# Gated cross-attention with a ternary feed-forward: queries made a step earlier, VectorE's side work placed ahead of the reciprocal

### What is the reference?

```python
# attention; q = layernorm(x), k = v = ctx
energy = einsum('nqhd,nkhd->nhqk', q, k)
energy = where(mask == 0, -1e20, energy)
attn = softmax(energy / sqrt(128), axis=3)
out = einsum('nhql,nlhd->nqhd', attn, v).reshape(N, 128, 128)
x = x + tanh(g_xattn) * (out @ w_out.T + b_out)

# feed-forward, hidden width 512
def bitlinear(x, w_latent):
    scale = clip(mean(abs(w_latent), axis=1, keepdims=True), 1e-5, None)
    tern = clip(round(w_latent / scale), -1, 1)
    return x @ (tern * scale).T
z = layernorm(x)
h = bitlinear(z, w_fc) + gate * (z @ v.T @ fast_b.T @ u.T)
r = maximum(h, 0)
x = x + tanh(g_ffn) * bitlinear(r * r, w_proj)
```

### What was edited?

Three things are moved; no arithmetic is added or left out.

- The queries of a batch are normalized seven steps ahead rather than six. In the steps that transpose queries (every fourth, but for step 1) TensorE does it ahead of the values product rather than behind the denominators, and ScalarE copies them out before it normalizes the next batch and before it copies the maxima.
- On VectorE the pieces of the ternary weights come ahead of the reciprocal of their step rather than behind the product `on`.
- The feed-forward's statistics and normalized rows of the first group go tile by tile into steps 20 to 29, and the statistics of the second group into steps 25 to 29 with the variance in step 30, all ahead of the reciprocal. The normalized rows of the second group go into step 32 rather than 33, behind `on`. GpSimd's reciprocal deviations follow the variances, in steps 25 and 31 rather than 29 and 32.

```diff
--- before.py
+++ after.py
@@ -41,9 +41,9 @@
-STATS_AHEAD, Q_AHEAD, BIAS_AHEAD = 12, 6, 3
+STATS_AHEAD, Q_AHEAD, BIAS_AHEAD = 12, 7, 3
 EARLY_STATS = {0: (8, 9), 1: (10, 11), 2: (12, 13, 14)}
-EARLY_Q = {0: (4, 5, 6)}
+EARLY_Q = {0: (4, 5, 6), 1: (7,), 2: (8, 9)}
@@ -54,6 +54,11 @@
 SUM_FC, SCALES_FC, COMPARE_FC, SUM_PROJ, SCALES_PROJ, COMPARE_PROJ = 9, 10, (11, 13, 14, 15), 17, 18, (19, 21)
 ROUND_FC, SCALE_FC, TURN_FC = (17, 18, 19), 22, 23
 ROUND_PROJ, SCALE_PROJ, TURN_PROJ = (22, 23, 24), 26, 27
+
+
+GROUP_STATS = (((20, 0), (20, 1), (22, 2), (22, 3)), ((25, 0), (27, 1), (28, 2), (29, 3)))
+GROUP_VARIANCE = (24, 30)
+GROUP_ROWS = ((26, 0), (27, 1), (28, 2), (29, 3))
 EXP_LATE, VALUES_LATE, PROJECT_LATE = 1, 2, 3
 LAST_STEP = B - 1 + PROJECT_LATE
@@ -300,6 +305,10 @@
             return (i + 3) // TG if i % TG == 1 and (i + 3) // TG < NG else None
+        def queries_late(i):
+
+            return queries_of(i) is not None and i == 1
+
         def tiles(n):
             return X[:, bass.ds(TG * n, TG)]
@@ -500,10 +509,8 @@
                     rounding(ROUND_FC.index(i), s_compared, HB, 0, t_fc, d_fc, w_fc_n)
                 if i in ROUND_PROJ:
                     rounding(ROUND_PROJ.index(i), s_compared, HB + 2, 1, t_proj, d_proj, w_proj_n)
-                if i == B - 3:
-                    group_deviation(0)
-                if i == B:
-                    group_deviation(1)
+                if i - 1 in GROUP_VARIANCE:
+                    group_deviation(GROUP_VARIANCE.index(i - 1))
             with pool.Fori(2, NG) as n:
                 pool.wait_ge(s_fvar, n + 1)
@@ -619,6 +626,8 @@
                     scale_proj()
                 if i == TURN_PROJ:
                     w_proj()
+                if queries_of(i) is not None and not queries_late(i):
+                    transposed_queries(queries_of(i))
                 for b in q_of(i):
                     queries(b)
                 if keys_of(i) is not None:
@@ -627,7 +636,7 @@
                     act.wait_ge(s_maxT, i + 1)
                     wait(act, s_ST, HALVES * (i - 1))
                     nc.scalar.activation(nmaxT[i % 2][:], pMaxT, ACT.Copy).then_inc(s_nmaxT, 1)
-                if queries_of(i) is not None:
+                if queries_late(i):
                     transposed_queries(queries_of(i))
             def normalized(n, bank):
@@ -765,6 +774,42 @@
                 nc.vector.tensor_reduce(nmax[b % 2][:, g, 0:GH],
                                         pMaxima[g][:, 0:GK].rearrange("p (j v k) -> p v j k", j=NJ, k=KJ),
                                         AX.XY, ALU.max, negate=True).then_inc(s_smax, 1)
+
+            def group_stats(n, tiles_=range(TG)):
+                wait(dve, s_x1, TG * n + tiles_[-1] + 1)
+                for t in tiles_:
+                    last = nc.vector.bn_stats(fstats[:, t], tiles(n)[:, t])
+                if tiles_[-1] == TG - 1:
+                    last.then_inc(s_fstats, 1)
+
+            def group_variance(n):
+
+                for t in range(TG):
+                    last = nc.vector.bn_aggr(fmv[:, t], fstats[:, t])
+                last.then_inc(s_faggr, 1)
+                dve.wait_ge(s_faggr, n + 1)
+                nc.vector.tensor_scalar(fveps[:], fmv[:, :, 1], EPS, None, ALU.add).then_inc(s_fvar, 1)
+
+            def group_norm(n, tiles_=range(TG)):
+                dve.wait_ge(s_frstd, n + 1)
+                wait(dve, s_fT, n)
+                for t in tiles_:
+                    last = nc.vector.tensor_scalar(xn[:, t], tiles(n)[:, t], fmv[:, t, 0:1], frstd[:, t:t + 1],
+                                                   ALU.subtract, ALU.mult)
+                if tiles_[-1] == TG - 1:
+                    last.then_inc(s_xn, 1)
+
+            def group_pieces(i):
+                for n in range(2):
+                    for at, t in GROUP_STATS[n]:
+                        if i == at:
+                            group_stats(n, range(t, t + 1))
+                    if i == GROUP_VARIANCE[n]:
+                        dve.wait_ge(s_fstats, n + 1)
+                        group_variance(n)
+                for at, t in GROUP_ROWS:
+                    if i == at:
+                        group_norm(0, range(t, t + 1))
             def step(i):
                 if batch(i):
@@ -790,6 +835,8 @@
                     b = i - PROJECT_LATE
                     dve.wait_ge(s_xb, b + 1)
                     nc.vector.tensor_tensor(X[:, b], proj(i), X[:, b], ALU.add).then_inc(s_x1, 1)
+                group_pieces(i)
+                weights(i)
                 if batch(i - VALUES_LATE):
                     b = i - VALUES_LATE
                     dve.wait_ge(s_av, b + 1)
@@ -798,28 +845,6 @@
                     dve.wait_ge(s_rden, b + 1)
                     wait(dve, s_proj, b)
                     nc.vector.tensor_tensor(on[:], pAV[:, 0:SQ], rden[:], ALU.mult).then_inc(s_on, 1)
-
-            def group_stats(n):
-                wait(dve, s_x1, TG * (n + 1))
-                for t in range(TG):
-                    last = nc.vector.bn_stats(fstats[:, t], tiles(n)[:, t])
-                last.then_inc(s_fstats, 1)
-
-            def group_variance(n):
-
-                for t in range(TG):
-                    last = nc.vector.bn_aggr(fmv[:, t], fstats[:, t])
-                last.then_inc(s_faggr, 1)
-                dve.wait_ge(s_faggr, n + 1)
-                nc.vector.tensor_scalar(fveps[:], fmv[:, :, 1], EPS, None, ALU.add).then_inc(s_fvar, 1)
-
-            def group_norm(n):
-                dve.wait_ge(s_frstd, n + 1)
-                wait(dve, s_fT, n)
-                for t in range(TG):
-                    last = nc.vector.tensor_scalar(xn[:, t], tiles(n)[:, t], fmv[:, t, 0:1], frstd[:, t:t + 1],
-                                                   ALU.subtract, ALU.mult)
-                last.then_inc(s_xn, 1)
             def squares(n, ahead):
@@ -904,20 +929,9 @@
                     fill_queries(0, (0, 1))
                 if i == 4:
                     fill_queries(0, (2, 3))
-                weights(i)
                 if i == TURN_FC:
                     fc_weights()
-                if i == B - 4:
-                    group_stats(0)
-                    dve.wait_ge(s_fstats, 1)
-                    group_variance(0)
-                if i == B - 2:
-                    group_norm(0)
                 if i == B:
-                    group_stats(1)
-                    dve.wait_ge(s_fstats, 2)
-                    group_variance(1)
-                if i == B + 1:
                     group_norm(1)
             def group(n, ahead):
@@ -1120,12 +1134,15 @@
                 if keys_of(i) is not None:
                     pe.wait_ge(s_smax, GROUPS * i + MAX_PLACE[2])
                     transposed_keys(keys_of(i))
+                if queries_of(i) is not None and not queries_late(i):
+                    pe.wait_ge(s_smax, GROUPS * i + MAX_PLACE[2])
+                    transposed_queries(queries_of(i))
                 if batch(i - VALUES_LATE):
                     values(i - VALUES_LATE)
                     denominators(i - VALUES_LATE)
-                if batch(i) and (i in SMALL_STEPS + (TURN_FC, TURN_PROJ) or queries_of(i) is not None):
+                if batch(i) and (i in SMALL_STEPS + (TURN_FC, TURN_PROJ) or queries_late(i)):
                     pe.wait_ge(s_smax, GROUPS * i + MAX_PLACE[2])
-                if queries_of(i) is not None:
+                if queries_late(i):
                     transposed_queries(queries_of(i))
                 if i == SMALL_STEPS[0]:
                     w_out_and_fast()
```

### What does the profiler show before the change?

One profiled execution on the slowest core, in us unless ns is written; L12 is line 12 of the kernel. 1 busy time (PEld: TensorE's weight loads), 2 busy tenths in 40 slices (PEclk: granted clock), 3 DMA queues, 4 the chain that ended last, 5 costly groups with the idle time before them and its releaser, 6 DMA issues.

```text
span 218.7 us, 7951 instructions
## 1 busy us (share of the span) xinstructions
PE 200.9 (92%) x3008; PEld 139.5 (64%) x3008; DVE 170.5 (78%) x494; ACT 125.3 (57%) x237; POOL 130.7 (60%) x207
## 2 busy tenths in 40 slices
PE   7879989899899998999999899689799999999994
PEld 2343655776666766666677677457486687668764
DVE  4887788888898988997888788894688668876652
ACT  1785649759768857866886864354225324522540
POOL 7696799689679669899989877665300111011000
PEclk9995999999999999999999999999999999999999
DMA  6987947542356355310210210000001101110111
GB/s 162 183 158 112 237 115 145 121 126 64 73 144 126 94 118 120 78 29 3 49 40 3 58 29 3 3 3 3 0 1 52 48 0 48 48 46 2 48 48 48
DMA packets 25313, 15.25 MB, mean 70 GB/s; under 512 B 3135, under 2 KB 23712, under 8 KB 25280
## 3 DMA queue, kind: packets, MB, share of 16 engines
q1 hardware_dynamic: 23520, 14.32, 28.2%
q0 software_dynamic: 608, 0.23, 0.7%
q10 hardware_dynamic: 1152, 0.25, 0.7%
HBM read 9.54 MB, written 2.10 MB: 53 GB/s over the span
## 4 chain that ended last, share of the span: by engine, by line
PE 62%; ACT 14%; DVE 10%; issue 7%; DMA 3%; SPq 2%; ACTq 0%; DVEq 0%
PE pAV L1162 12%; PE pAV L1081 8%; PE pST L1154 6%; PE pS L1154 6%; ACT PT L566 5%; PE pAV L1089 5%; PE pS L1041 4%; PE pST L1057 4%; DVE rden L797 4%; ACT KX L541 3%; DMA X<-in_x_dram 3%; PE pS L1116 2%; PE pT L980 2%; DVE nmax L765 2%; PE pST L1052 2%
## 5 line engine op out<-in xcount | busy, mean ns | idle before, releaser
L435 POOL TENSOR_TENSOR PT<-PT 104x256 f32<-104x256 f32 x64 | 46.8, 732 | 22.3 <-ACT PT L566 22.3
L566 ACT ACTIVATE PT<-pST 104x768 f32<-104x768 f32 x64 | 48.4, 813 | 12.8 <-PE pST L1066 12.8
L765 DVE TENSOR_REDUCE nmax<-pS 128x4 bf16<-128x312 f32 x96 | 44.0, 469 | 1.5 <-PE pS L1038 1.4
L797 DVE RECIPROCAL rden<-pAV 128x128 f32<-128x128 f32 x32 | 30.6, 958 | 16.6 <-PE pAV L1089 16.6
L448 POOL TENSOR_TENSOR vx<-CV,headv 104x384 f32<-104x384 f32 x32 | 32.7, 1023 | 3.2 <-issue 3.2
L510 POOL TENSOR_TENSOR frstd<-fveps,minus_half 128x4 f32<-128x4 f32 x6 | 6.0, 1006 | 38.6 <-DVE fveps L814 38.6
L1081 PE MATMUL pAV<-PT,vx 104*32 104x128 f32 x768 | 27.6, 277 | 1.4 <-DVE X L792 1.0
L1041 PE MATMUL pS<-KM,QM 128*128 128x312 bf16 x84 | 23.6, 300 | 5.7 <-DVE nmax L765 5.6
L1162 PE MATMUL pAV<-w2T,r 128*128 128x128 f32 x240 | 28.3, 275 | 0.1
L1162 PEld LDWEIGHTS pAV<-w2T,r 128*128 128x128 f32 x240 | 27.6, 192 | 0.8 <-issue 0.8
L641 ACT ACTIVATE r<-pS 128x512 f32<-128x512 f32 x16 | 9.6, 597 | 30.8 <-PE pS L1154 30.8
(11 more groups left out here) (157 smaller groups left out, 346.9 us busy)
## 6 DMA issues: line engine op xcount, KB each, us to landing
CV<-in_ctx_dram SPq DMA_DIRECT2D x24, 104.0 KB
KM<-KXb SPq DMA_DIRECT2D x28, 78.0 KB, 2.5
out_dram<-X SPq DMA_DIRECT2D x7, 256.0 KB, 2.3
CV<-in_ctx_dram SPq DMA_DIRECT2D x12, 100.0 KB
QM<-QTb SPq DMA_DIRECT2D x28, 32.0 KB, 2.3
CV<-in_ctx_dram SPq DMA_DIRECT2D x16, 52.0 KB
C<-in_ctx_dram SPq DMA_DIRECT2D x1, 616.0 KB
X<-in_x_dram SPq DMA_DIRECT2D x2, 256.0 KB, 3.7
```

Of the source, the lines that this page charges most:

```text
L435: nc.gpsimd.tensor_tensor(PT2[b % 2][:, pair], PT[b % 2][:, pair, 0], PT[b % 2][:, pair, 1], ALU.add).then_inc(s_PT2, 1)
L566: nc.scalar.activation(PT[b % 2][:, pair].rearrange("r g j q -> r g (j q)"), st[0:JR, pair, 0:NJ * SQ], ACT.Exp, scale=float(D) ** -0.5).t ...
L765: nc.vector.tensor_reduce(nmax[b % 2][:, g, 0:GH], pMaxima[g][:, 0:GK].rearrange("p (j v k) -> p v j k", j=NJ, k=KJ), AX.XY, ALU.max, nega ...
L797: nc.vector.reciprocal(rden[:], pAV[:, SQ:2 * SQ]).then_inc(s_rden, 1)
```

### How fast was the old version?

| what | value |
|---|---|
| time, median of 3 | 221.59 us (221.56 to 223.13) |
| the profiled execution | 220.84 us, its span 218.7 us |
| PE busy | 200.9 us, 92% of the span |
| DVE busy | 170.5 us, 78% |
| ACT busy | 125.3 us, 57% |
| POOL busy | 130.7 us, 60% |
| chain that ended last, by engine | PE 62%, ACT 14%, DVE 10%, issue 7%, DMA 3%, SPq 2% |

### What was expected?

TensorE was taken to set the end, with only its waits to win. Gains of 4.2 us (maxima), 1.4 us (queries) and 0.2 us (second group's rows) sum to 5.8 us: 221.6 - 5.8 = 215.8 us, range 213.2 to 219.0 us.

### Did it help?

The kernel now needs 1.3% more time.

The kernel became slower: 225.56 us, median of 6, against 221.57 us; the ratio is 1.0128, with a 95% interval of 1.007 to 1.0186. (Some executions of every kernel here ran at a lower TensorE clock and took some per cent longer; the ratios, and the single times and ranges given beside them, leave those out, the medians do not.) That is 2.8 us slower, where 5.8 us less was forecast. The execution that the profile took is one of the longer ones, 226.47 us, beside 220.84 us for the one before, so its trace shows more loss than the ratio does.

A forecast was written before the change was run, and what follows sets the result against it.

The forecast's parts named there:

- TensorE's waits are what can be won: TensorE with batches in flight: busy mostly, so only its waits can shrink: 5.6 us maxima, 1.7 us queries, 1.4 us copies.
- Tiles of 0.2 to 0.3 us fit into VectorE's idle 0.5 us ahead of each reciprocal, pieces of 0.5 to 0.8 us overhang it by some tenths: 4.2 of the 5.6 us of waiting for the maxima come back.: VectorE ahead of each reciprocal: tiles and pieces moved into idle time cut TensorE's 5.6 us wait for maxima by 4.2 us.
- The earlier queries bring 1.4 us.: Queries turned and copied ahead of the values product: most of 1.7 and 1.4 us goes, part returns; 1.4 us won.
- The rows of the second group leave the drain steps early: 0.2 us.: Feed-forward rows of the second group in the drain steps: moving them earlier wins 0.2 us.
- The way to the other side: Values-to-first-maximum ring: some 20 pieces, tiles, transposes each add 0.15 to 0.2 us net, giving 224 us; slower by over 1%: 0.04.

### Why was the prediction wrong?

**The main cause of the outcome.** The weight comparisons, the addition of epsilon and the normalized rows are scalar operations from SBUF to SBUF on VectorE, and GpSimd's instructions hold them up: in the changed kernel 16 of 19 of them ended 0.02 to 0.30 us behind the end of a GpSimd instruction, 14 at the first such end and two only after passing two and three. Ahead of the reciprocal they meet GpSimd's longer instructions (values by heads, 1.0 us; pair sums, 0.7 us), where behind the product they had mostly met the bias of 0.45 us or the last part of a pair sum. In the changed kernel a comparison of 512 columns took 2.43 us (0.52 us before) and an addition on 4 columns 3.10 us (0.51 us before); VectorE was 7.6 us longer busy with the same instructions, and TensorE's wait for the row maxima grew from 5.6 to 9.3 us. With the comparisons and the additions of epsilon written as reductions of the same shapes in the same new places (the normalized rows left as they were) the kernel took 215.97 us, 0.9779 (0.9722 to 0.9836) of the kernel before, where the changed kernel was at 1.0128 (1.007 to 1.0186). The kernel before with the same reductions took 220.48 and 221.27 us, so the form alone does not make the difference. With VectorE untouched and GpSimd's rounding cut to 4 columns that comparison and that addition took 0.87 and 0.42 us, and the kernel was at 0.9855 (0.9722 to 0.9989). This is what the Trainium skill states in "SBUF — State Buffer", section "Who interferes with whom": VectorE and GpSimd share a pair of ports under an exclusive lock, a scalar operation of VectorE in a two-port mode takes it, and a reduction never does. By that rule, the traces agree on who is held up: scalar operations on 4 to 512 columns took from 0.28 up to 3.10 us, reductions a constant 0.16, 0.28 and 0.68 us on 4, 128 and 512 columns.

**"TensorE's waits are what can be won."** Right in the main. The three waits that the prediction counted (for the maxima, the queries and the copies) came to 10.2 us in the changed kernel (225.56 us), 8.7 us in the kernel before (221.57 us), 7.4 us with the weight pieces put back behind the product with the reciprocal (220.29 us) and 2.6 us with the reductions (215.97 us). The waits are those of one profiled execution each and do not give the time to the microsecond: with the earlier queries alone they came to 7.8 us, 0.9 us less than before, and the time did not fall.

**"Tiles of 0.2 to 0.3 us fit into VectorE's idle 0.5 us ahead of each reciprocal, pieces of 0.5 to 0.8 us overhang it by some tenths: 4.2 of the 5.6 us of waiting for the maxima come back."** This is the step that failed: the wait grew by 3.7 us, to 9.3 us. The durations were read where the pieces stood before, and taken along to the new place as if they belonged to the instruction. They belong to the place too: the comparisons of 128 columns took 0.27 to 0.58 us in the kernel before and 0.28 to 1.05 us after. The old trace held the warning: there the same comparison of 128 columns took 0.28 us in one step and 0.58 us in another. The reading of the idle time itself was sound. With comparisons and additions that keep their durations the whole change was worth 2.2% (1.6 to 2.8%), 4.9 us by the ratio, near the 5.8 us that were forecast, and the wait for the maxima fell by 3.2 us, to 2.4 us.

**"The earlier queries bring 1.4 us."** Wrong as well, and small. Alone on the kernel before, they gave 1.0031 (0.9994 to 1.0068) of its time, no gain. The waits of 1.7 us for the queries and 1.4 us for the copies did go, but TensorE's wait for the maxima rose from 5.6 to 7.8 us: with four transposes ahead of the values product, the reciprocal of such a step came 0.5 to 0.8 us later. The prediction named this return and left 1.4 of the 3.1 us standing; 2.2 us came back as the longer wait, and in the time nothing was left. Where the last 0.9 us went is not shown.

**"The rows of the second group leave the drain steps early: 0.2 us."** About right, and too small to matter: from step 31 to 33 the changed kernel's lag fell by 0.4 us, where with the earlier queries alone it stayed at 0.91 us.

**What was left out.** A stop of TensorE costs more than its length. Behind stops of 2.0 and 2.4 us the granted clock was 0.55 and 0.56 for almost 4 us, and the values product behind each took 1.51 us in place of 0.86 us. In the profiled execution the lag behind the kernel before grew by 4.4 us over steps 24 and 25, of which the stop is 2.42 us; some 2.8 us of the lag were won back later.

**The way to the other side** that the prediction named was that some 20 pieces, tiles and transposes each lengthen the path from the values product over the reciprocal to the next first maximum by 0.15 to 0.2 us, for 224 us. Its own numbers give 3 to 4 us, so 224.6 to 225.6 us, and that the measured time lies there is partly luck. Many small delays did happen: against the same kernel with reductions, 2.2 us were lost from step 9 to step 18. But they come from hold-ups by GpSimd and not from the pieces' own length, and the two long stops of steps 19 and 24 cost more: 3.1 and 3.9 us by the same comparison, with the slow clock behind them.

**Open.** The profiled execution of the changed kernel is among its longest (226.47 us; others were 223.23 to 224.64 us), and how often the 3.10 us occurs is not known: with the weight pieces put back alone, the same addition took 1.12 us. It ended there at 124.24 us, 0.04 us behind the end of a GpSimd instruction (124.20 us) with the next one already begun, after passing one such end. So close neighbours mostly let VectorE in and sometimes not, and what decides it was not tried. The 2.43 us came back to the hundredth when only the feed-forward's pieces were moved away; in both kernels the comparison began 0.01 us before a GpSimd instruction did.

### What carries over to other kernels?

An idle stretch on VectorE is only free for instructions that GpSimd does not hold up: before moving a scalar operation from SBUF to SBUF, look at GpSimd's timeline over the new place, and move reductions, statistics and operations on PSUM first (here they took the same time in either place). A waiting instruction counts as busy, so idle time does not show it; a duration that varies between equal instructions of one trace (0.28 and 0.58 us here) marks one that can change when it is moved. Where several things are moved together, time them apart: here the weight pieces moved by one line decided between 0.9945 and 1.0128.

### What did the runs show of the hardware?

- One VectorE instruction can be held up over several of GpSimd's: the addition on 4 columns took 3.10 us, across the rest of one and all of three more GpSimd instructions that ran without a gap, and a comparison of 2.43 us ran over two ends. The fourteen others that were held up waited for one end only. The Trainium skill, in "SBUF — State Buffer", section "Who interferes with whom", says that whoever issues first gets the shared ports for the whole instruction and the other is blocked. By that rule, the fourteen agree; in the other two the next instruction of GpSimd went ahead of one of VectorE that was already waiting.
- How long behind the end of the GpSimd instruction a held-up scalar operation ends goes by its width, in every trace of this case: 0.02 to 0.04 us on 4 columns, 0.07 to 0.09 us on 128, 0.28 to 0.31 us on 512.
- The hold-up seems to go both ways: the GpSimd addition on 4 columns inside which the comparison of 2.43 us ended took 0.40 us, where the seven others of that trace took 0.20 to 0.22 us.
- The same kind of instruction on one column was not held up: in step 18, with GpSimd busy without a gap, the four scalar operations on 128x1 took 0.14, 0.15, 0.14 and 0.21 us, as in the kernel before. On 128x4 in step 10 the three took 0.80, 0.65 and 0.50 us (0.26, 0.17 and 0.17 us before).
- The scalar comparison of 512 columns took 0.48 us at its shortest and the reduction of the same shape 0.68 us: the form that is held up is the faster one while GpSimd is out of its way, and the slower one (2.43 us) when it is not.
